# In the rounds with gate parts, the one-hot comparison is made plain on VectorE and weighed on ScalarE

## The chip, the cores and the metric

The kernel runs on one core of a Trainium2 chip. The metric is the device time of one execution in microseconds (us); lower is better. Engines are named as the profile names them: PE is TensorE (PEld its weight loads), DVE is VectorE, ACT is ScalarE, POOL is GpSimd, SP is SyncE. PEclk is the clock that PE was granted, as a share of 2.4 GHz.

## What is computed

Two graph layers over 6250 nodes of 256 features and 106250 edges. The second layer is the one that matters here. Its node features are h; each edge carries weights `iw` and `ow`:

```python
feat_in = h @ W_in + b_in
feat_out = h @ W_out + b_out
a_in = jax.ops.segment_sum(feat_in[src] * iw[:, None], dst, num_segments=N)
a_out = jax.ops.segment_sum(feat_out[dst] * ow[:, None], src, num_segments=N)
a = jnp.concatenate((a_in, a_out), axis=1)
xi = a @ W_x2i + b_x2i
hh = h @ W_h2h
i_i, i_n = jnp.split(xi, 2, axis=1)
h_i, h_n = jnp.split(hh, 2, axis=1)
input_gate = jax.nn.sigmoid(i_i + h_i)
new_gate = jnp.tanh(i_n + h_n)
h = new_gate + input_gate * (h - new_gate)
```

The kernel sums rows of x1 (the first layer's result) over the edges first, and multiplies the sums with folded weights `m_in`, `m_out`, `m_h` afterwards.

## The kernel before, in words

Nodes lie in 49 blocks of 128, edges in 928 tiles of 128 records (`srt`, one record of 8 words per edge: SLOC is the place of the destination in its block, WIN the weight `iw`). Four tiles (U = 4) are a group, four groups (R = 4) a round, and there are 58 rounds.

The sum `a_in` of one group goes through five steps:
- POOL gathers 4 x 128 rows of x1 into `rows_buf` with four indirect DMAs (L526). It waits until DVE has put the indices (`idx_stage`), and until PE has used the rows of the group four places earlier.
- DVE makes four weighted one-hot matrices `onehot_w` (`in_hot`, L1454): 1 where iota equals the edge's place, times the edge's weight, both in one instruction per tile. This is done one group ahead: at its step for group g, DVE makes the matrices of group g+1. `in_hot` waits until PE is done with group g-1, whose buffer it writes.
- PE multiplies one-hot and rows into two banks of PSUM (`in_group`, L947, 8 matmul records for 4 tiles). It waits for the one-hots, for the rows and for the adds that empty its banks.
- DVE adds the two banks of group g-2 to the accumulator `acc` (`add1`, L1442), after `in_hot` of group g+1. PE's group g needs these adds.
- DVE puts the indices for the group four places on (`in_index`, L1175).

The order on each engine is written out by hand in Python; each engine runs its own list and they meet in counting semaphores (`scaled` for the one-hots, `sums` for PE's groups, `added` for the adds, `got` for the rows).

Rounds 0 to 38 also carry the sums of `a_out`. Rounds 39 to 55 are the rounds with parts: beside the four groups, three node blocks go through the part of the gates that depends on `a_out` and x1. In such a round c counts these blocks (0, 1, 2) and r the groups (0 to 3):
- PE transposes block c after group r = c (`part_turns`, L966 and L968), and multiplies it after group r = c+1 (`part_gates`, L976, 8 matmuls of 512 columns).
- ACT copies the transposed block out of PSUM (`take_part`, L701) and, one block or more ahead, the sums to be transposed (`take_sum`, L696).
- DVE turns the product into a row of the part (`part_made`, L1474 to L1480, five instructions) in its step r = c+2: block 0 at r = 2, block 1 at r = 3, block 2 at r = 0 of the next round.
- SP writes it to memory and loads the next x1.

Round 55 has only one block. Rounds 56 and 57 have none. Behind them comes the final stage (L1010, L1019, L1547 and others), which finishes the gates and the layer norm. Semaphore `made` counts the parts made, `turns`, `copied` and `gates` the steps between.

Of the kernel before, what the change touches and what calls it, by code (L numbers as in the profile page):

```python
# [5 lines left out]
P = 128  # L6
N, E, D, MUL = 6250, 106250, 256, 64
NB = -(-N // P)
# [21 lines left out]
U = 4  # L30
R = 4
UT = U * R
# [59 lines left out]
def build(nc, x, src_t, dst_t, attr_t, iw_t, ow_t, emb, w_big, fc1, fc2,  # L92
          gamma, beta, w_in_t, b_in, w_out_t, b_out, w_x2i, b_x2i, w_h2h, out):
    with ExitStack() as ctx:
# [3 lines left out]
        def sem(name):  # L98
            return ctx.enter_context(nc.semaphore(name))
# [161 lines left out]
        qs = {n: sem(f"s_q_{n}") for n in ("hot", "sums", "added", "zero")}  # L261
        s_sum_ps, s_sq, s_sq_ps, s_mean = sem("s_sum_ps"), sem("s_sq"), sem("s_sq_ps"), sem("s_mean")
        s_bnv, s_bnsd, s_bn, s_bn_ps, s_bn_t = (sem(n) for n in ("s_bnv", "s_bnsd", "s_bn", "s_bn_ps", "s_bn_t"))
        s_vec, s_ready = sem("s_vec"), sem("s_ready")
        pt = {n: sem(f"s_part_{n}") for n in ("sum", "turns", "copied", "gates", "made")}
        pt_load, pt_out = ([sem(f"s_part_{n}{j}") for j in range(3)] for n in ("load", "out"))
# [318 lines left out]
        def _(act):  # L585
# [114 lines left out]
                act.wait_ge(pt["gates"], b + 1)  # L700
                nc.scalar.copy(part_t[c], ps[4 + c % 2][:, :]).then_inc(pt["copied"], 1)  # L701

            def part_round(j, parts, sums, following):
                for r in range(R):
                    if 0 < r <= parts:
                        take_part(3 * j + r - 1, r - 1)
                    if sums and r < 2:
                        take_sum(3 * j + r + 1, r + 1)
                    if following and r == R - 1:
                        take_sum(3 * j + 3, 0)  # L710
# [7 lines left out]
            act.wait_ge(qs["added"], 2 * LAG + PAIRS)  # L718
            for c in range(3):
                take_sum(c, c)  # L720
            part_round(0, 3, False, True)
            with act.Fori(1, NB // 3) as j:
                part_round(j, 3, True, True)
            part_round(NB // 3, 1, False, False)


            for c in range(3):
# [300 lines left out]
        def _(dve):  # L1028
# [425 lines left out]
                    ins = V.tensor_scalar(onehot_w[:, r % 2, u, :], iota_row[:, :], loc, w, ALU.is_equal, ALU.mult)  # L1454
                ins.then_inc(k1["scaled"], 1)

            def in_group(i, r, blocks):
                in_hot(i + (r + 1) // R, (r + 1) % R)
                for n in range(2):
                    add1(blocks[2 * r + n], 2 * r + n, LAG + 2 * R * i + 2 * r + n)  # L1460

# [49 lines left out]
            def in_part_round(i, made):  # L1511
                blocks = load_blocks(2 * R * i, 2 * R)
                for r in range(R):
                    in_group(i, r, blocks)
                    in_index(i, r)
                    if r in made:
                        part_made(*made[r])
# [34 lines left out]
            def weigh(b):  # L1552
                h = part_ring[b % RING][:, 2 * D:3 * D]
                dve.wait_ge(fin["less"], b + 1)
                V.tensor_tensor(h, h, gate[b % 4], ALU.mult).then_inc(fin["part"], 1)
# [88 lines left out]
```

## Time and profile before

| | us |
|---|---|
| median of 3 runs | 4158.25 |
| lowest and highest | 4152.37 and 4162.47 |
| the profiled execution's own time | 4164.85 |
| its span | 4163.1 |
| rounds 39 to 55 (from DVE's first step to PE's start of round 56) | 3552 to 3957 |
| rounds 56 and 57 with the last adds | 3957 to 4004.3 |
| final stage | 4004.3 to 4163 |

The profile shows one execution. A row of the timeline has the start of an instruction or of a run of like ones, the time from first start to last end, the engine, the line, the tensors written and read, the count, and in brackets how long the engine had been idle and what ended that. A row of the grouped views has count, busy time, mean duration and the idle time ahead. A row of the waits names who waited for whom, for how long in all, how often, and the longest.

### The profile page before, as it was taken

The page shows a single profiled execution, that of the slowest core. Times are in us where ns is not written, and L with a number is a line of the kernel's source. Part 1 is how long each engine was busy: PE and PEld are TensorE (multiplying, and loading weights), DVE is VectorE, ACT ScalarE, POOL GpSimd, SP SyncE. Part 2 cuts the span into 40 slices and gives each one's busy share as a digit, 9 for nine tenths or more (in the row PEclk, how much of TensorE's full clock was granted, in tenths as well). Part 3 has the DMA queues.
Part 4 walks back from the last instruction along what each step waited for, and adds up shares of the span by engine and source line. Part 5 has one row for each costly group of instructions (what it writes and reads, how often), then busy time and mean ns, then how long its engine had stood idle before and what let it go on. Part 6 is the DMA issues. An engine that isn't in the chain of part 4 may idle for free.

```text
span 4163.1 us, 74358 instructions
## 1 busy us (share of the span) xinstructions
PE 3054.4 (73%) x12374; PEld 2283.8 (55%) x12375; DVE 2871.8 (69%) x7811; ACT 1963.1 (47%) x5692; POOL 2934.4 (70%) x3106
## 2 busy tenths in 40 slices
PE   6567777777777677666666666659999989888876
PEld 2255555555555565554545545547777777555532
DVE  8589899999998765555555555546666666666657
ACT  8366666666666423333333333346666655111025
POOL 7577777777777417777777777777777777766644
PEclk9889999999999889888788788879999999999979
DMA  3144454333333492222222222248888888555535
GB/s 108 56 102 111 111 110 106 103 102 103 103 103 102 137 308 102 102 102 103 102 102 103 102 102 103 103 158 265 265 265 264 265 263 260 165 173 170 167 134 203
DMA packets 386340, 614.91 MB, mean 148 GB/s; under 512 B 180498, under 2 KB 206844, under 8 KB 386044
## 3 DMA queue, kind: packets, MB, share of 16 engines
q0 software_dynamic: 133632, 366.51, 28.1%
q1 hardware_dynamic: 252668, 247.96, 19.2%
q8 instruction: 13, 0.21, 0.0%
q14 instruction: 27, 0.22, 0.0%
HBM read 421.83 MB, written 192.40 MB: 148 GB/s over the span
## 4 chain that ended last, share of the span: by engine, by line
PE 24%; issue 22%; POOL 17%; DVE 14%; DMA 12%; DVEq 5%; ACT 4%; ACTq 1%; POOLq 1%; SPq 0%
POOL rows_buf L526 14%; DMA edge_rows<-rows_buf,idx_out 8%; PE ps L947 8%; PE ps L887 4%; PE ps L957 3%; PE ps L976 3%; DVE acc L1442 3%; POOL msg L477 2%; ACT rows_buf L659 2%; DMA rows_buf<-in_x,idx_stage 2%; DVE msg L1336 2%; DVE onehot_w L1454 2%; PE ps L872 2%; POOL edge_rows L560 1%; PE ps L821 1%
## 5 line engine op out<-in xcount | busy, mean ns | idle before, releaser
L526 POOL DMA_INDIRECT rows_buf<-in_x,idx_stage x928 | 908.7, 979 | 314.2 <-issue 275.0
L526 POOL DMA_INDIRECT rows_buf<-x_rows,idx_stage x928 | 883.3, 952 | 349.2 <-issue 236.5
L560 POOL DMA_INDIRECT edge_rows<-rows_buf,idx_out x928 | 917.2, 988 | 301.0 <-issue 198.8
L821 PE MATMUL ps<-rows_buf,onehot_w 128*128 128x256 f32 x1856 | 578.4, 393 | 359.8 <-DVE acc L1188 156.4
L659 ACT ACTIVATE rows_buf<-ps,srt 128x257 f32<-128x257 f32 x928 | 399.8, 476 | 797.4 <-PE ps L887 508.7
L628 ACT ACTIVATE msg<-rows_buf,srt 128x64 f32<-128x64 f32 x2088 | 523.8, 334 | 394.5 <-DMA rows_buf<-in_x,idx_stage 389.5
L947 PE MATMUL ps<-rows_buf,onehot_w 128*128 128x257 f32 x1856 | 482.3, 405 | 177.4 <-DVE acc L1442 177.4
L821 PEld LDWEIGHTS ps<-rows_buf,onehot_w 128*128 128x128 f32 x1856 | 335.3, 190 | 489.0 <-issue 257.8
L887 PE MATMUL ps<-acc,onehot 128*128 x1856 | 579.2, 468 | 3.1 <-ACT rows_buf L659 3.1
L823 PE MATMUL ps<-msg,onehot 128*128 128x256 f32 x1856 | 554.6, 380 | 0.0
L947 PEld LDWEIGHTS ps<-rows_buf,onehot_w 128*128 128x128 f32 x1856 | 357.5, 199 | 282.6 <-DVE acc L1442 222.0
L1454 DVE TENSOR_SCALAR onehot_w<-iota_row,srt 128x128 f32<-128x128 f32 x932 | 267.6, 364 | 325.9 <-PE ps L947 258.0
L872 PE MATMUL ps<-ident,loc_stage 128*128 128x128 f32 x928 | 180.8, 328 | 407.4 <-DVE loc_stage L1327 407.2
L887 PEld LDWEIGHTS ps<-acc,onehot 128*128 128x128 f32 x1856 | 427.7, 242 | 75.1 <-issue 3.8
L688 ACT ACTIVATE onehot<-iota_row,msg 128x128 f32<-128x128 f32 x928 | 296.4, 390 | 319.6 <-DMA msg<-edge_rows 270.3
L957 PE MATMUL ps<-msg,wbig 128*128 128x257 f32 x1856 | 432.8, 381 | 1.4 <-ACT wbig L690 1.2
L872 PEld LDWEIGHTS ps<-ident,loc_stage 128*128 128x128 f32 x928 | 118.4, 160 | 501.5 <-DVE loc_stage L1327 492.9
L957 PEld LDWEIGHTS ps<-msg,wbig 128*128 128x128 f32 x1856 | 349.8, 190 | 59.8 <-issue 9.0
L823 PEld LDWEIGHTS ps<-msg,onehot 128*128 128x128 f32 x1856 | 353.9, 191 | 50.2
L1365 DVE COPY rows_buf<-srt 128x4 f32 (+1 forms) x232 | 40.2, 173 | 437.5 <-DMA edge_rows<-rows_buf,idx_out 437.4
L1188 DVE TENSOR_TENSOR acc<-acc,ps 128x512 f32 x468 | 317.7, 679 | 4.9 <-PE ps L823 4.4
L633 ACT ACTIVATE onehot_w<-onehot,srt 128x128 f32<-128x128 f32 x928 | 292.9, 386 | 6.7 <-DVE onehot L1209 6.7
(245 smaller groups left out, 4274.1 us busy)
## 6 DMA issues: line engine op xcount, KB each, us to landing
msg<-edge_rows SPq DMA_DIRECT2D x232, 516.0 KB, 4.0
edge_rows<-prod SPq DMA_DIRECT2D x104, 258.0 KB, 6.6
gate_parts<-msg SPq DMA_DIRECT2D x49, 512.0 KB, 2.7
srt<-gate_parts SPq DMA_DIRECT2D x49, 512.0 KB, 6.4
rows_buf<-in_x,idx_stage POOLq DMA_INDIRECT x928
edge_rows<-rows_buf,idx_out POOLq DMA_INDIRECT x928, 2.5
rows_buf<-x_rows,idx_stage POOLq DMA_INDIRECT x928
srt<-rec_list SPq DMA_DIRECT2D x464, 8.0 KB
```

What stands on the lines that cost most here:

```text
L526: pool.indirect_dma_start(out=rows_buf[:, U * r + u, 0:width], out_offset=None, in_=table, in_offset=bass.IndirectOffsetOnAxis(ap=idx_stag ...
L560: pool.indirect_dma_start(out=rows_dram, out_offset=bass.IndirectOffsetOnAxis(ap=idx_out[:, r, u:u + 1], axis=0), in_=rows_buf[:, U * r + ...
L628: nc.scalar.activation(msg[:, r % 2, u, MUL * (m + 1):MUL * (m + 2)], rows_buf[:, U * r + u, 0:MUL], ACT.Copy, scale=cm)
L659: nc.scalar.activation(rows_buf[:, U * r + u, 0:XD], ps[2 + u][:, 0:XD], ACT.Copy, scale=w).then_inc(o["ready"], 1)
L821: pe.matmul(bank[:, 0:D], onehot_w[:, r % 2, u, :], rows_buf[:, U * r + u, 0:D], start=u % 2 == 0, stop=False, skip_group_check=True)
L823: ins = pe.matmul(bank[:, D:2 * D], onehot[:, r % 2, u, :], msg[:, r % 2, u, :], start=False, stop=u % 2 == 1, skip_group_check=True)
L872: ins = pe.transpose(ps[r % 2][:, P * u:P * u + P], loc_stage[:, r % 2, u:u + 1].to_broadcast([P, P]), ident[:, :])
L887: pe.matmul(ps[2 + u][:, 0:XD], onehot[:, r % 2, u, :], acc[:, bass.ds(AD * blocks[2 * r + u // 2], XD)], start=True, stop=True).then_inc( ...
L947: ins = pe.matmul(bank[:, 0:XD], onehot_w[:, r % 2, u, :], rows_buf[:, U * r + u, 0:XD], start=u % 2 == 0, stop=u % 2 == 1, skip_group_che ...
L957: ins = pe.matmul(bank[:, 0:XD], hot_out[:, n % 2, u, :], out_ring[n % 3][:, XR * u:XR * u + XD], start=u % 2 == 0, stop=u % 2 == 1, skip_ ...
L1188: V.tensor_tensor(to, to, ps[pair][:, :], ALU.add).then_inc(k0["added"], 1)
L1454: ins = V.tensor_scalar(onehot_w[:, r % 2, u, :], iota_row[:, :], loc, w, ALU.is_equal, ALU.mult)
```

## The change

For the groups from (39, 1) to (57, 3), written (round, r), the one-hot work is split. DVE makes the plain comparison for all four tiles of a group in one instruction of 128 x 512 elements into `onehot` (`in_flags`), still one group ahead, and ACT makes `onehot_w` from it with four instructions that multiply by the edge weight (`weigh`). DVE's comparison no longer waits for PE; it waits until ACT has read the buffer of the flags two groups earlier (`scaled`). The wait for PE is moved into `in_group`, ahead of the adds, and asks for group g-2 where `in_hot` asked for group g-1. On ACT, `weigh` of group r stands ahead of `take_part` and `take_sum` of the same r. In the rounds before 39 `in_hot` stays, and the new wait in `in_group` asks for less than `in_hot` has just waited for.

```diff
+        s_flags1 = sem("s_flags1")
...
+            def weigh(j, r):
+                i = j + PART0
+                act.wait_ge(s_flags1, R * j + r)
+                act.wait_ge(k["sums"], R * i + r + R - 1)
+                for u in range(U):
+                    w = srt[:, bass.ds(UT * i + U * r + u, 1), WIN]
+                    ins = nc.scalar.activation(onehot_w[:, r % 2, u, :], onehot[:, r % 2, u, :], ACT.Copy, scale=w)
+                ins.then_inc(k["scaled"], 1)
+
-            def part_round(j, parts, sums, following):
+            def part_round(j, parts, sums, following, first=0):
                 for r in range(R):
+                    if r >= first:
+                        weigh(j, r)
                     if 0 < r <= parts:
                         take_part(3 * j + r - 1, r - 1)
...
-            part_round(0, 3, False, True)
+            part_round(0, 3, False, True, 1)
...
+            with act.Fori(NB // 3 + 1, ROUNDS - PART0) as j:
+                part_round(j, 0, False, False)
...
-            def in_group(i, r, blocks):
-                in_hot(i + (r + 1) // R, (r + 1) % R)
+            def in_flags(i, r):
+                t = bass.ds(UT * i + U * r, U)
+                dve.wait_ge(k1["scaled"], R * i + r + 1)
+                V.tensor_tensor(onehot[:, r % 2, :, :], srt[:, t, SLOC:SLOC + 1].to_broadcast([P, U, P]),
+                                iota_row[:, :].unsqueeze(1).to_broadcast([P, U, P]), ALU.is_equal
+                                ).then_inc(s_flags1, 1)
+
+            def in_group(i, r, blocks, ahead=in_hot):
+                ahead(i + (r + 1) // R, (r + 1) % R)
+                dve.wait_ge(k1["sums"], R * i + r + R - 1)
                 for n in range(2):
                     add1(blocks[2 * r + n], 2 * r + n, LAG + 2 * R * i + 2 * r + n)
...
-                    in_group(i, r, blocks)
+                    in_group(i, r, blocks, in_flags)
```

DVE in round 55, step r = 1, before: the end of `part_made`, then `in_hot` of group r = 2, the two adds and the indices (the loop of rounds 40 to 54 has the same order with register work between).

```order
L1480 TENSOR_TENSOR msg<-msg 128x256 [waits s_dve]
L1454 TENSOR_SCALAR onehot_w<-iota_row,srt 128x128 [waits s_dve,s_sums_in]
L1454 TENSOR_SCALAR onehot_w<-iota_row,srt 128x128 x3
L1442 ISA [waits s_added_in]
L1442 TENSOR_TENSOR acc<-acc,ps 128x257
L1442 ISA [waits s_added_in]
L1442 TENSOR_TENSOR acc<-acc,ps 128x257
L1175 CAST idx_stage<-srt 128x4 [waits s_got_in1]
```

The same step after the change (lines are those of the changed kernel):

```order
L1504 TENSOR_TENSOR msg<-msg 128x256 [waits s_dve]
L1476 TENSOR_TENSOR onehot<-srt,iota_row 128x512 [waits s_dve,s_scaled_in]
L1458 ISA [waits s_added_in,s_sums_in]
L1458 TENSOR_TENSOR acc<-acc,ps 128x257
L1458 ISA [waits s_added_in]
L1458 TENSOR_TENSOR acc<-acc,ps 128x257
L1191 CAST idx_stage<-srt 128x4 [waits s_got_in1]
```

Four instructions have become one, the wait for `sums` has moved behind it onto the first add, and a wait for `scaled` stands where it was.

ACT in round 39 before, from the last copies of sums ahead of it:

```order
L696 COPY msg<-acc 128x257 [waits s_q_added]
L696 COPY msg<-acc 128x257 x2
L701 COPY wbig<-ps 128x512 [waits s_part_gates,s_part_turns] x2
L701 COPY prod<-ps 128x512 [waits s_part_gates,s_part_turns]
L696 COPY msg<-acc 128x257 [waits s_part_made]
```

The same place after the change:

```order
L697 COPY msg<-acc 128x257 x2
L712 ACTIVATE onehot_w<-onehot,srt 128x128 [waits s_sums_in,s_flags1]
L712 ACTIVATE onehot_w<-onehot,srt 128x128 x3
L702 COPY wbig<-ps 128x512 [waits s_part_gates,s_part_turns]
L712 ACTIVATE onehot_w<-onehot,srt 128x128 [waits s_sums_in,s_flags1]
L712 ACTIVATE onehot_w<-onehot,srt 128x128 x3
L702 COPY wbig<-ps 128x512 [waits s_part_gates,s_part_turns]
L712 ACTIVATE onehot_w<-onehot,srt 128x128 [waits s_sums_in,s_flags1]
L712 ACTIVATE onehot_w<-onehot,srt 128x128 x3
L702 COPY prod<-ps 128x512 [waits s_part_gates,s_part_turns]
L697 COPY msg<-acc 128x257 [waits s_part_made]
```

Four multiplications of group r now stand ahead of each copy of a transposed block, and queue behind the copy of the block before.

DVE in the rounds before 39, step r = 1, after the change:

```order
L1470 TENSOR_SCALAR onehot_w<-iota_row,srt 128x128 [waits s_sums_in]
L1470 TENSOR_SCALAR onehot_w<-iota_row,srt 128x128 x3
L1458 ISA [waits s_added_in,s_sums_in]
L1458 TENSOR_TENSOR acc<-acc,ps 128x257
L1458 ISA [waits s_added_in]
L1458 TENSOR_TENSOR acc<-acc,ps 128x257
L1191 CAST idx_stage<-srt 128x4 [waits s_got_in1]
```

Before, the same rows stood there, with `s_added_in` alone on the first add: the new wait rides on a row that was there.

## Rows read from the trace of the kernel before

**Rows 1.** Windows: us, busy time of each engine with counts, PEclk, DMA share, GB/s.

```profile
2790.00:3540.00 750.00, 679.95 (x3014) 563.25 (x3012) 487.16 (x1506) 450.93 (x1128) 568.00 (x598) 1.00 0.84 264
3552.00:3957.00 405.00, 333.78 (x1132) 207.15 (x1132) 257.83 (x726) 44.70 (x97) 264.72 (x278) 0.95 0.53 169
3957.00:4004.30 47.30, 26.38 (x64) 17.64 (x64) 16.60 (x56) 0.00 (x0) 18.32 (x20) 0.63 0.31 101
```

**Rows 2.** Waits in 3552 to 3957: total us, times, longest.

```profile
PE ps L947 <- DVE acc L1442: 73.2, 35, 5.4
```

**Rows 3.** Timeline of PE: groups (40, 1), (45, 1), (45, 2), (46, 0), (46, 1), (55, 1).

```profile
3582.62 3.28 PE L947 MATMUL ps<-rows_buf,onehot_w 128*128 128x257 f32 x8 [2.71 <-DVE acc L1442]
...
3703.58 2.00 PE L947 MATMUL ps<-rows_buf,onehot_w 128*128 128x257 f32 x8 [2.67 <-DVE acc L1442]
...
3709.29 1.90 PE L947 MATMUL ps<-rows_buf,onehot_w 128*128 128x257 f32 x8
...
3721.55 2.00 PE L947 MATMUL ps<-rows_buf,onehot_w 128*128 128x257 f32 x8 [1.31 <-DVE acc L1442]
...
3726.66 3.61 PE L947 MATMUL ps<-rows_buf,onehot_w 128*128 128x257 f32 x8 [2.67 <-DVE acc L1442]
...
3941.51 3.66 PE L947 MATMUL ps<-rows_buf,onehot_w 128*128 128x257 f32 x8 [2.35 <-DVE acc L1442]
```

**Rows 4.** Timeline of DVE in the same round, steps r = 0 and 1.

```profile
3719.46 1.21 DVE L1454 TENSOR_SCALAR onehot_w<-iota_row,srt 128x128 f32<-128x128 f32 x4 [2.19 <-issue]
3720.49 0.42 DVE L1442 TENSOR_TENSOR acc<-acc,ps 128x257 f32 x1
...
3721.49 0.68 DVE L1474 TENSOR_TENSOR msg<-ps,v_h 128x512 f32<-128x512 f32 x1
3722.09 0.41 DVE L1475 TENSOR_TENSOR msg<-msg,bn_a 128x256 f32<-128x256 f32 x1
...
3724.55 1.14 DVE L1454 TENSOR_SCALAR onehot_w<-iota_row,srt 128x128 f32<-128x128 f32 x4 [0.48 <-DVE msg L1480]
3725.61 0.41 DVE L1442 TENSOR_TENSOR acc<-acc,ps 128x257 f32 x1
```

**Rows 5.** Groups of instructions, shapes apart: shapes, count, busy us, mean ns, idle before.

```profile
L1209 DVE TENSOR_TENSOR onehot<-srt,iota_row 128x128 f32<-128x128 f32 x928 | 208.7, 287 | 5.8 <-PE ps L823 1.6
L1334 DVE TENSOR_TENSOR msg<-srt,msg 128x800 f32<-128x800 f32 x58 | 57.5, 992 | 0.0
L1341 DVE TENSOR_TENSOR msg<-srt 128x256 f32 x56 | 34.6, 617 | 0.0
L633 ACT ACTIVATE onehot_w<-onehot,srt 128x128 f32<-128x128 f32 x928 | 292.9, 386 | 6.7 <-DVE onehot L1209 6.7
```

**Rows 6.** Timeline of PE: group (39, 1), group (56, 0), group (57, 3), final stage's first.

```profile
3559.89 2.00 PE L947 MATMUL ps<-rows_buf,onehot_w 128*128 128x257 f32 x8 [1.26 <-DVE acc L1442]
...
3957.96 3.16 PE L947 MATMUL ps<-rows_buf,onehot_w 128*128 128x257 f32 x8 [2.41 <-DVE acc L1442]
...
3997.58 3.80 PE L947 MATMUL ps<-rows_buf,onehot_w 128*128 128x257 f32 x8 [2.46 <-DVE acc L1442]
...
4004.30 1.12 PE L1010 MATMUL ps<-ident,acc 128*128 128x128 f32 x4 [2.92 <-DVE acc L1442]
```

**Rows 7.** Timeline of DVE: the first of the four last adds.

```profile
4002.09 0.42 DVE L1442 TENSOR_TENSOR acc<-acc,ps 128x257 f32 x1 [4.49 <-PE ps L947]
```

**Rows 8.** Timeline of POOL: first gathers of groups (56, 1) and (57, 3), the last gather.

```profile
3945.99 0.94 POOL L526 DMA_INDIRECT rows_buf<-x_rows,idx_stage  x1 [1.73 <-PE ps L947]
...
3980.43 0.94 POOL L526 DMA_INDIRECT rows_buf<-x_rows,idx_stage  x1 [1.47 <-PE ps L947]
...
3984.19 0.95 POOL L526 DMA_INDIRECT rows_buf<-x_rows,idx_stage  x1 [0.30 <-issue]
```

**Rows 9.** Timeline, first layer: a group's last gather, DVE's step that waited for it.

```profile
909.36 1.02 POOL L526 DMA_INDIRECT rows_buf<-in_x,idx_stage  x1 [0.30 <-issue]
...
913.56 0.17 DVE L1175 CAST idx_stage<-srt 128x4 int32 x1 [0.52 <-DMA rows_buf<-in_x,idx_stage]
```

More of the change, by code:

```diff
@@ L701, in take_part @@
                 nc.scalar.copy(part_t[c], ps[4 + c % 2][:, :]).then_inc(pt["copied"], 1)
-            def part_round(j, parts, sums, following):
+            k = loops["in"]
+            def weigh(j, r):
[7 more added lines that the diff above has]
+            def part_round(j, parts, sums, following, first=0):
                 for r in range(R):
+                    if r >= first:
+                        weigh(j, r)
                     if 0 < r <= parts:
```

## Prediction

> **What bounds the kernel now.** I read the windows first, to see which engine is full in which stretch. In rounds 0 to 38 (2790 to 3540) POOL carries 598 gathers in 750 us, one per 1.254 us, which is its bare pitch (0.95 us and 0.30 us of issue), and DMA is at 0.84 [rows 1]. POOL sets the pace there and what DVE does is covered. In rounds 39 to 55 (3552 to 3957) no engine is full: PE 334 of 405 us, POOL 265 (278 gathers x 1.254 = 349 with issue), DVE 258, and ACT only 45 [rows 1]. So the pace is set by a chain across engines. The waits name it: PE stood 73.2 us in 35 waits for the adds of L1442 [rows 2], and 405 - 334 = 71 us is all its idle time. The timelines of PE and DVE show where in a round. PE waits twice: 1.31 us ahead of group r = 0 and 2.67 us ahead of r = 1 [rows 3]. Ahead of r = 2 and 3 it comes straight from a product of parts. Both times DVE had to finish a `part_made` before it could make the four one-hots and then the adds that PE waits for: one-hots at 3719.46, adds at 3720.49, PE at 3721.55; one-hots at 3724.55, adds at 3725.61, PE at 3726.66 [rows 3, 4]. The one-hots made there are for the next group. PE does not need them yet; they only stand ahead of the adds. From (45, 1) to (46, 1) a round takes 3726.66 - 3703.58 = 23.08 us at full clock, and the chain runs through both DVE steps.
>
> In rounds 56 and 57 the chain is tighter. `in_hot` for group g+1 waits for PE's group g-1, the adds come behind it, and PE's group g behind them, so PE and DVE take turns. Eight groups from 3957.96 end with 3997.58 + 3.80 [rows 6], the last gather starts at 3984.19 [rows 8], and PE is at 26 of 47 us and a clock of 0.63 [rows 1].
>
> **The DVE step gets shorter.** Removed: four comparisons, from whose start to the first add it is 1.03 to 1.06 us [rows 4]. Added: one comparison of 512 elements. The trace has this form (a `srt` column broadcast against iota) at 128 elements, 287 ns, and at 800, 992 ns [rows 5]: 1.05 ns an element, so 0.69 us at 512. The next instruction starts about 0.07 us before a DVE one ends (0.68 long, next after 0.61) [rows 4]. So 0.62 us, a saving of 0.43 us. Bounds: at the 128-element rate, 4 x 287 = 1.15 us, no saving; at the rate of the strided form L1341 (617 ns at 256), 1.23 us, a loss of 0.1 [rows 5]. I take 0.69, since the 800-element row has the same pattern and lies beyond 512.
>
> The saving lies on the path wherever PE waits for the adds: at r = 0 in rounds 40 to 55 and at r = 1 in rounds 39 to 55, 33 of the 35 waits of [rows 2]: 33 x 0.43 = **14.2 us**. At r = 2 and 3 the saving is covered by PE's own 3.4 us product.
>
> A rule of the Trainium skill speaks against this. It (VectorE: DVE Perf Modes, the perf-mode tier table and the errata) gives an fp32 `tensor_scalar` in SBUF twice the rate of `tensor_tensor`, with 58 cycles fixed. By its figures, as an estimate, four comparisons take 4 x 127 = 508 ns and the new one 594 ns; the step would grow by 0.09 us. The rows show the four at over 1 us, so I do not follow it.
>
> **The wait for PE goes back one group.** It only counts where PE has just run g-1 and has nothing else. At (39, 1) PE idled 1.26 us after (39, 0), which ran at half clock [rows 6]; the adds can now come during (39, 0), which gives 1.26 - 0.43 = **0.8 us** more. In the other rounds with parts the group before had long ended when DVE came.
>
> **Rounds 56 and 57.** DVE's adds for group g now need only PE's g-2, so PE can run g and g+1 back to back (2.0 us, 3.8 us at half clock). Late is then the gather: POOL's pitch for four is 4 x 1.254 = 5.02 us, against 5.7 us a group now. From the first gather of (56, 1) at 3945.99 [rows 8] POOL then runs without waits, and (57, 3) is six groups further: 3945.99 + 6 x 5.02 = 3976.1, against 3980.43 now [rows 8]. Its last gather ends 4.7 us later, 3980.8. Rows were seen by DVE 3.2 us after the end of a group's last gather (910.38 to 913.56) [rows 9]: 3984.0. PE at half clock 3.8 us, 3987.8; from PE's end to the last adds 0.7 us and 2.2 us to the final stage as now (4001.38, 4002.09, 4004.30) [rows 6, 7]: 3990.7. Against 4004.30 that is **13.6 us**. Bounds: with PE at full clock 1.8 us more; if POOL keeps its present start, 4.3 us less. The final stage's loads are released by DVE's last index step, which moves with the gathers, so it starts with the same lead.
>
> **What is added on ACT.** 75 groups x 4 multiplications; the same form takes 386 ns each and 1.26 us for four (292.9 us for 232 groups) [rows 5]. ACT is 11% busy there [rows 1], so it is covered if the order is right. With t = 0 at PE's start of r = 1, `weigh` for r = 3 stands behind the copy of block 1, whose transposes end by 3709.29, t = 5.7 [rows 3]; it is done at about t = 7.7, and PE wants it at 11.3. `weigh` for r = 0 stands behind the copies at t = 11.3 to 12.3, done at 13.8, wanted at 17.5. `weigh` for r = 1 has its flags at 16.5, done at 18, wanted at 22. DVE's new wait for `scaled` asks for these two steps earlier and is met by 7 us or more. The copies of blocks 1 and 2, which feed the products, have about 1.1 us to spare and nothing of `weigh` falls just ahead of them. Cost nothing; the margin is 3.6 us. In rounds 0 to 38 the new wait costs nothing either, as POOL sets the pace.
>
> **The clock.** Nine of the 33 groups ahead of which PE idled ran at half clock (3.28 us at (40, 1), the first, to 3.66 at (55, 1), the last; 3.61 at (46, 1) against 2.00 at (45, 1), after the same idle of 2.67 us) [rows 3]. Each costs 1.6 us on the path. All had idled 2.35 us or more. With 0.43 us less, the stretch ahead of r = 1 falls to 2.24 us. I take two drops fewer, **3.2 us**; the ends are none (14.4 us) and all 17 rounds (8 more, a loss of 12.9).
>
> **Sum.** 14.2 + 0.8 + 13.6 + 3.2 = 31.8 us. Against the profiled execution's 4164.85 that is 4133.1; it ran 6.6 us above the median of the runs, so for the median 4158.25 - 31.8 = **4126.5 us**.
>
> **The rivals.**
> - The clock holds throughout: the shorter idle stretches no longer let it fall. 28.6 + 14.4 = 43.0 us, 4115.3. For it: no drop after an idle stretch under 2.3 us in these rounds. Against it: the same 2.67 us led both ways, so the stretch alone does not decide. 0.17.
> - The clock falls in every round: 28.6 - 12.9 = 15.7 us, 4142.6. For it: a shorter round can fall in step with whatever decides. 0.10.
> - The new comparison is no shorter than the four. The 14.2 us go, and with them the clock's 3.2: 14.4 us, 4143.9; with L1341's rate 33 x 0.1 more, 4147. For it only the far row L1341; against it L1209 and L1334 [rows 5]. 0.06. The Trainium skill (VectorE: DVE Perf Modes, the perf-mode tier table) would end here.
> - The change does less than it says in rounds 56 and 57: something other than the turns with DVE holds PE's groups (the copies from POOL's start, the rows' landing), and only half of the 13.6 us comes: 4133. It lies in the forecast's range. 0.08.
> - Slower: ACT's order becomes the bound. `weigh` for r = 3 is queued behind the copy of block 1, PE's group r = 3 waits for it, and the product behind that. It decides once `weigh` is over 3.6 us later than worked out, and to eat the 1.9 us a round gained it must be 5.5 us late; at 7 us late it gives 17 x 1.5 = 25 us, 4184. For it: one queue, three waits a round. Against it: the margins above, and ACT's idle time. 0.04.
> - The forecast, two drops fewer or so: 0.55. Its own range is 4119 to 4135, two drops either way and 4 us for the sizes.
>
> The range reaches down to the clock that holds with a full-clock tail and the spread of a median (4110) and up to the comparison that is no shorter (4146). About 0.2% (8 us) is what a measurement of this kernel can tell from no change. Slower by more: 0.04, the last rival. Within: 0.03, half of the comparison's 0.06, for a clock that falls each round as well. Faster by more: 0.93.
>
> **What would show it.** Right: L1476 as one DVE instruction of 0.65 to 0.72 us, adds 0.6 us behind its start; PE's idle ahead of r = 0 and 1 at 0.9 and 2.2 us; a round at 22.2 us; L712 on ACT at 386 ns, with no PE wait for it; the last gather 4 us earlier against the start of round 56, PE's last groups 5 us apart, waiting for gathers, 3 us behind them. The number of groups over 3 us long tells the clock's part. Wrong: PE waiting for L712 (ACT), DVE's L1476 waiting for ACT, L1476 over 1 us, or PE's last groups still 5.7 us apart with DVE's adds named.

## The result, and the profile after

| | before | after |
|---|---|---|
| median of 4 runs each, us | 4159.92 | 4117.68 |
| lowest and highest | 4152.37 and 4162.47 | 4112.18 and 4121.98 |
| the profiled execution, its span | 4164.85, 4163.1 | 4121.98, 4120.2 |

The ratio is 0.9901, with a 95% interval of 0.9889 to 0.9913. The change gained 42.2 us. 31.8 us were forecast, with 4119 to 4135 as the forecast's own range, so it gained more than that.

The page of the kernel after gives its span and each engine's busy time:

```profile
span 4120.2 us, 74458 instructions
...
PE 3049.2 (74%) x12374; PEld 2281.7 (55%) x12375; DVE 2840.4 (69%) x7583; ACT 2055.9 (50%) x5992; POOL 2939.5 (71%) x3106
```

Windows of the kernel after, columns as in [rows 1]: rounds 0 to 38, rounds 39 to 55, rounds 56 and 57, final stage.

```profile
2790.00:3540.00 750.00, 678.05 (x3011) 561.85 (x3010) 489.86 (x1508) 451.67 (x1130) 567.94 (x597) 1.00 0.84 264
3549.00:3926.00 377.00, 334.00 (x1129) 205.44 (x1130) 228.46 (x519) 128.45 (x370) 269.09 (x275) 0.95 0.57 180
3926.00:3963.20 37.20, 22.84 (x69) 16.25 (x67) 13.51 (x35) 8.94 (x28) 22.19 (x23) 0.81 0.43 130
3963.20:4120.00 156.80, 108.65 (x294) 47.86 (x294) 112.92 (x259) 89.22 (x217) 69.27 (x98) 0.94 0.53 194
```

In rounds 39 to 55 PE does the same 334 us of work in 377 us where it took 405, at the same mean clock of 0.95. ACT went from 45 to 128 us. Rounds 0 to 38 are as they were.

Waits in 3549 to 3926 of the kernel after (total us, times, longest), to be held against [rows 2]:

```profile
PE ps L963 <- DVE acc L1458: 46.1, 33, 5.0
ACT onehot_w L712 <- DVE onehot L1476: 44.0, 34, 5.8
DVE onehot L1476 <- ACT onehot_w L712: 1.3, 1, 1.3
```

PE waits for DVE's adds as before, 46.1 us instead of 73.2. There is no row in which PE waits for ACT's one-hots (L712): ACT waits for DVE's flags and not the other way, but for one 1.3 us at the end.

Timeline of DVE in the kernel after, steps r = 0 and r = 1 of one round, which answer to [rows 4]:

```profile
3704.19 0.69 DVE L1476 TENSOR_TENSOR onehot<-srt,iota_row 128x512 f32<-128x512 f32 x1 [1.64 <-issue]
3704.80 0.41 DVE L1458 TENSOR_TENSOR acc<-acc,ps 128x257 f32 x1
...
3708.66 0.73 DVE L1476 TENSOR_TENSOR onehot<-srt,iota_row 128x512 f32<-128x512 f32 x1 [0.29 <-DVE msg L1504]
3709.32 0.41 DVE L1458 TENSOR_TENSOR acc<-acc,ps 128x257 f32 x1
```

The comparison takes 0.69 us and the first add starts 0.61 to 0.66 us after it, as worked out. But the stall ahead of it is shorter too: 1.64 us where it was 2.19 at r = 0, and 0.29 where it was 0.48 at r = 1. That was not in the forecast.

Timeline of PE in the kernel after: groups (39, 0) and (39, 1), then r = 1 of a round at full clock, r = 0 and r = 1 of the next, and (55, 1); [rows 3] and [rows 6] have those of before.

```profile
3550.86 3.67 PE L963 MATMUL ps<-rows_buf,onehot_w 128*128 128x257 f32 x8 [5.03 <-DVE acc L1458]
...
3554.82 1.90 PE L963 MATMUL ps<-rows_buf,onehot_w 128*128 128x257 f32 x8
...
3665.62 2.00 PE L963 MATMUL ps<-rows_buf,onehot_w 128*128 128x257 f32 x8 [2.03 <-DVE acc L1458]
...
3682.61 2.00 PE L963 MATMUL ps<-rows_buf,onehot_w 128*128 128x257 f32 x8 [0.33 <-DVE acc L1458]
...
3687.16 3.44 PE L963 MATMUL ps<-rows_buf,onehot_w 128*128 128x257 f32 x8 [2.11 <-DVE acc L1458]
...
3913.81 1.97 PE L963 MATMUL ps<-rows_buf,onehot_w 128*128 128x257 f32 x8 [2.09 <-DVE acc L1458]
```

PE idles 0.33 us ahead of r = 0 (1.31 before) and 2.1 ahead of r = 1 (2.67 before). From r = 1 to r = 1 a round takes 3687.16 - 3665.62 = 21.54 us at full clock instead of 23.08. Groups at half clock still come, (3687.16) is one: nine from round 40 to 55, as many as before. None of the nine is at half clock from end to end: they last 2.43 to 3.44 us, and the rest of the drop falls on the product behind them. From r = 1 to r = 2 it is 7.40 us for all nine and 5.71 for the others. So groups over 3 us, the sign that the prediction named for the clock, would count only four.

Timeline of PE in the kernel after, the end of rounds 56 and 57 and the final stage's first:

```profile
3946.82 3.67 PE L963 MATMUL ps<-rows_buf,onehot_w 128*128 128x257 f32 x8 [3.06 <-DMA rows_buf<-x_rows,idx_stage]
3951.83 2.00 PE L963 MATMUL ps<-rows_buf,onehot_w 128*128 128x257 f32 x8 [1.34 <-DMA rows_buf<-x_rows,idx_stage]
...
3956.80 3.43 PE L963 MATMUL ps<-rows_buf,onehot_w 128*128 128x257 f32 x8 [2.98 <-DMA rows_buf<-x_rows,idx_stage]
3963.16 0.65 PE L1026 MATMUL ps<-ident,acc 128*128 128x128 f32 x4 [2.93 <-DVE acc L1458]
```

The groups stand 5.0 us apart and wait for gathered rows. In the kernel before they waited for DVE's adds, 6.16 us apart in these two rows of its timeline (2.37 us of idle time and 3.8 at half clock):

```profile
3963.48 3.80 PE L947 MATMUL ps<-rows_buf,onehot_w 128*128 128x257 f32 x8 [2.37 <-DVE acc L1442]
3969.64 3.79 PE L947 MATMUL ps<-rows_buf,onehot_w 128*128 128x257 f32 x8 [2.37 <-DVE acc L1442]
```

Timeline of POOL in the kernel after: the first gather of (56, 1), counted back from the last, a stretched one, and the last.

```profile
3917.97 0.95 POOL L527 DMA_INDIRECT rows_buf<-x_rows,idx_stage  x1 [0.30 <-issue]
...
3920.48 1.41 POOL L527 DMA_INDIRECT rows_buf<-x_rows,idx_stage  x1 [0.30 <-issue]
...
3953.94 0.95 POOL L527 DMA_INDIRECT rows_buf<-x_rows,idx_stage  x1 [0.30 <-issue]
```

**Where the 42.9 us between the two spans came from**, by the starts of PE's groups:

| stretch | before | after | less | forecast |
|---|---|---|---|---|
| start to (39, 0) | 3553.98 | 3550.86 | 3.1 | 0 |
| A: (39, 0) to (55, 1) | 387.5 | 362.9 | 24.6 | 18.2 |
| B: (55, 1) to the final stage | 62.8 | 49.35 | 13.4 | 13.6 |
| final stage | 158.8 | 157.0 | 1.8 | 0 |

Of the first row 0.4 us are the shorter wait at (39, 0); the rest lies in code that is the same, and the kernels below reach (39, 0) anywhere from 3544.9 to 3548.1, among them one with the DVE code of before (3546.6).

### The profile page after: what moved, and what is told of

Same layout as the page of the kernel before. It is cut to its first block, busy times and chain, and to the rows that moved or that the text cites. A ratio compares the mean times of both kernels' runs of the same rounds, so it can differ in the third digit from the quotient of the medians.

```text
span 4120.2 us, 74458 instructions
## 1 busy us (share of the span) xinstructions
PE 3049.2 (74%) x12374; PEld 2281.7 (55%) x12375; DVE 2840.4 (69%) x7583; ACT 2055.9 (50%) x5992; POOL 2939.5 (71%) x3106
## 4 chain that ended last, share of the span: by engine, by line
PE 25%; issue 22%; POOL 18%; DVE 13%; DMA 11%; DVEq 4%; ACT 4%; POOLq 1%; ACTq 1%; SPq 0%
POOL rows_buf L527 15%; DMA edge_rows<-rows_buf,idx_out 8%; PE ps L963 7%; PE ps L903 4%; PE ps L973 3%; PE ps L992 3%; DVE acc L1458 3%; POOL msg L478 2%; PE ps L888 2%; ACT rows_buf L660 2%; DVE msg L1352 2%; DMA rows_buf<-in_x,idx_stage 1%; POOL edge_rows L561 1%; DVE onehot_w L1470 1%; PE ps L863 1%
## 5 line engine op out<-in xcount | busy, mean ns | idle before, releaser
L963 PE MATMUL ps<-rows_buf,onehot_w 128*128 128x257 f32 x1856 | 471.8, 398 | 143.2 <-DVE acc L1458 130.6
L1470 DVE TENSOR_SCALAR onehot_w<-iota_row,srt 128x128 f32<-128x128 f32 x628 | 181.3, 370 | 193.3 <-PE ps L963 172.9
```

The source lines that it names most:

```text
L963: ins = pe.matmul(bank[:, 0:XD], onehot_w[:, r % 2, u, :], rows_buf[:, U * r + u, 0:XD], start=u % 2 == 0, stop=u % 2 == 1, skip_group_che ...
```

## The experiments

The theory after the result had three parts. The step of DVE is shorter by its instructions and by the stall ahead of them; the moved wait lets rounds 56 and 57 be paced by the gathers; and what PE idles in a round decides how often its clock falls. For each run A and B are the stretches of the table above, and "halved" counts the groups wholly or partly at half clock (over 2.4 us long) at r = 0 or 1 in rounds 40 to 55 (nine before, nine after).

**The old wait back.** The new comparison and ACT's weighing stay; the wait for PE's last group is asked ahead of the comparison again.

```diff
             def in_flags(i, r):
                 t = bass.ds(UT * i + U * r, U)
                 dve.wait_ge(k1["scaled"], R * i + r + 1)
+                dve.wait_ge(k1["sums"], R * i + r + R - 1)
```

> The changed kernel, but DVE's comparison waits for PE's group g-1 again, as the weighted one-hots did. Theory (two separate gains: a shorter DVE step in the rounds with parts, and the moved wait in rounds 56 and 57 and at (39, 1)): the round at full clock stays at 21.5 us as in the changed kernel (before 23.1), the comparison's stall in issue ahead of r = 0 stays at 1.64 us if it comes from register work (and goes back to 2.19 us if it comes from the wait for PE); in rounds 56 and 57 a group of PE ends, then 0.3 + 0.6 + 1.1 us to the next, so at half clock 5.8 us a group and at full clock 4.0, and most of the 13.6 us there is lost. About 10 us slower than the changed kernel: 4128 (4123 to 4132), 0.993 of before. Rival (the moved wait is what gains in the rounds with parts too): back to 4150 or above.

Measured: 4124.62 us (4120.32 to 4127.3), ratio 0.992 (0.9906 to 0.9934). A 370.1, B 47.25, 11 halved. Timeline of PE in round 56 of this kernel:

```profile
3937.24 2.00 PE L963 MATMUL ps<-rows_buf,onehot_w 128*128 128x257 f32 x8 [1.83 <-DVE acc L1458]
3941.08 2.01 PE L963 MATMUL ps<-rows_buf,onehot_w 128*128 128x257 f32 x8 [1.83 <-DVE acc L1458]
```

PE and DVE take turns again, and still B is as short as with the moved wait. With the shorter step PE idles 1.83 us instead of 2.37, and the clock holds in seven of eight groups: 3.84 us a group instead of 6.16. All eight groups name DVE's adds and none the rows, so the end is set by these turns; the last gather ended at 3955.25, 2.7 us ahead of PE's last group (3957.98). The moved wait is not needed for the gain in rounds 56 and 57. The time lies in the expected range, but not for the expected reason, which was a loss in these two rounds. What it does give is 1.6 us at (39, 1). The rest of the 7.1 us that A lost is two more halved groups (3.4) and a stall of 1.72 and 0.38 us in place of 1.64 and 0.29 in each round (2.1).

**Four comparisons on DVE, plain.** The weighing stays on ACT.

```diff
-                V.tensor_tensor(onehot[:, r % 2, :, :], srt[:, t, SLOC:SLOC + 1].to_broadcast([P, U, P]),
-                                iota_row[:, :].unsqueeze(1).to_broadcast([P, U, P]), ALU.is_equal
-                                ).then_inc(s_flags1, 1)
+                for u in range(U):
+                    one = bass.ds(UT * i + U * r + u, 1)
+                    ins = V.tensor_tensor(onehot[:, r % 2, u:u + 1, :], srt[:, one, SLOC:SLOC + 1].to_broadcast([P, 1, P]),
+                                          iota_row[:, :].unsqueeze(1), ALU.is_equal)
+                ins.then_inc(s_flags1, 1)
```

> The changed kernel, but the comparison is four DVE instructions of 128x128 (one a tile) in place of one of 128x512. Theory (the step is worth its length wherever PE waits for the adds): four instructions of 287 ns take about 1.0 us from first start to the adds instead of 0.62, so 0.4 us more twice a round, 33 x 0.4 = 13 us, rounds of 22.4 us, rounds 56 and 57 unchanged as gathers set their pace: 4131 (4126 to 4136), 0.993 of before. The stall in issue ahead of r = 0 tells what shortened it: if it stays near 1.64 us it was the number of address registers ahead of the first instruction, if 2.2 us the number of instructions. Rival (taking the multiplication off DVE is all that counts, not the form of the comparison): no change from the changed kernel, 4118.

Measured: 4128.89 us (4124.69 to 4131.08), ratio 0.993 (0.9916 to 0.9943). A 374.9, B 48.0, 13 halved. Timeline of DVE in this kernel, step r = 0:

```profile
3707.06 0.90 DVE L1477 TENSOR_TENSOR onehot<-srt,iota_row 128x128 f32<-128x128 f32 x4 [1.64 <-issue]
3707.88 0.41 DVE L1458 TENSOR_TENSOR acc<-acc,ps 128x257 f32 x1
```

The stall is 1.64 us with four instructions as with one, so it isn't their number that shortened it. The adds come 0.82 us after the first comparison, not 0.61. A is 11.9 us longer than in the kernel after: 33 times 0.2 is 6.6, and four more halved groups are about the rest (6.8, which is 1.5 too much).

**The weight left out.** The kernel before, in which from round 39 on each one-hot is a comparison alone (its sums lack the edge weight there).

```diff
+            def in_plain(i, r):
...
+                    ins = V.tensor_scalar(onehot_w[:, r % 2, u, :], iota_row[:, :], loc, None, ALU.is_equal)
```

> The kernel before, but from round 39 on the one-hots are made without the edge weight: the same four tensor_scalar instructions on DVE with one per-partition operand in place of two (the weighing is left out). Nothing goes to ACT and every wait is as before. It measures what shortened the stall in issue ahead of DVE's step at r = 0 from 2.19 to 1.64 us. Theory (the second address worked out ahead of the first instruction): 1.6 to 1.7 us here too, and 0.3 to 0.4 us in place of 0.48 at r = 1. Rival (the form of the instruction or the wait for ACT in place of that for PE): 2.19 us stays. Time: 10 us or more under before if the stall goes, from it and from shorter instructions.

Measured: 4144.8 us in a single run, beside a median of 4157.8. A 378.2, B 60.4, 14 halved. Timeline of DVE, step r = 0, then the source view of the one-hots' line (ns, least, median, most) on DVE and on its sequencer DVEq:

```profile
3708.82 0.94 DVE L1461 TENSOR_SCALAR onehot_w<-iota_row,srt 128x128 f32<-128x128 f32 x4 [1.65 <-issue]
3709.61 0.41 DVE L1442 TENSOR_TENSOR acc<-acc,ps 128x257 f32 x1
```

```profile
L1461 DVE TENSOR_SCALAR onehot_w<-iota_row,srt x304: 267/282/492, 3544.3 to 3977.5; 128x128 f32<-128x128 f32 x152
L1461 DVEq FUSED_REGOPS  x272: 80/86/117, 3566.8 to 3977.3; - x136
```

The source view of the same line in the kernel before (3552 to 3957), and of the comparison in the kernel after:

```profile
L1454 DVEq FUSED_REGOPS  x488: 53/79/111, 3575.1 to 3956.5; - x163
L1454 DVE TENSOR_SCALAR onehot_w<-iota_row,srt x276: 328/345/589, 3551.9 to 3956.7; 128x128 f32<-128x128 f32 x138
```

```profile
L1476 DVE TENSOR_TENSOR onehot<-srt,iota_row x76: 682/693/764, 3549.2 to 3952.0; 128x512 f32<-128x512 f32 x76
L1476 DVEq FUSED_REGOPS  x68: 86/86/117, 3569.9 to 3951.9; - x68
```

The stall is the kernel after's, 1.65 us, with the instructions of the kernel before minus one operand and its multiplication. The comparison without the weight takes 282 ns instead of 345, and the adds come 0.79 us after its start, not 1.03.

The record of DVE's sequencer (DVEq) shows that the operand is less than half of the stall's 0.55 us. The step at r = 0 is the first behind the loop's branch, and in the stall the sequencer also loads the round's eight block numbers into registers (L1171, L1187 or L1188, `load_blocks`). Source view of that load in 3590 to 3920: before, last two rounds alone (the next run, which keeps the old one-hots here), weight left out, after.

```profile
L1171 DVEq TENSOR_LOAD <-block_dst x14: 801/826/1661, 3599.0 to 3909.3; - x14
L1188 DVEq TENSOR_LOAD <-block_dst x14: 599/602/606, 3589.9 to 3899.3; - x14
L1171 DVEq TENSOR_LOAD <-block_dst x15: 596/598/607, 3589.4 to 3917.0; - x15
L1187 DVEq TENSOR_LOAD <-block_dst x15: 594/597/609, 3590.4 to 3906.7; - x15
```

The whole stall, by the starts and ends of the sequencer's records (medians of rounds 41 to 54, us):

| part of the stall | before | last two rounds alone | weight left out | after |
|---|---|---|---|---|
| ahead of the load (branch, loop registers) | 0.74 | 0.63 | 0.52 | 0.51 |
| the load | 0.83 | 0.60 | 0.60 | 0.60 |
| behind the load (block, wait and operand registers) | 0.63 | 0.63 | 0.54 | 0.53 |
| in all | 2.20 | 1.87 | 1.65 | 1.64 |

The kernels of the first two columns have the same one-hots, with both operands and eight register records a group (488 for 61 groups before), and still differ by 0.33 us. So 0.33 of the 0.55 us go without an operand being taken away. The other 0.22 go with it: 0.10 behind the load, where the first two columns have two operand records ahead of the first instruction and the last two have one, and 0.11 ahead of the load. Why the branch and the load are slower in the kernel before was not found; with the extra matmuls on PE alone (below) they are as slow as before.

Round 55 is not in a loop that repeats. Its one-hot line has no register records, and there the operand costs nothing that can be seen: timeline of DVE at r = 0 and r = 1, before, then after.

```profile
3934.58 1.21 DVE L1454 TENSOR_SCALAR onehot_w<-iota_row,srt 128x128 f32<-128x128 f32 x4 [1.37 <-issue]
...
3939.34 1.22 DVE L1454 TENSOR_SCALAR onehot_w<-iota_row,srt 128x128 f32<-128x128 f32 x4 [0.15 <-DVE msg L1480]
```

```profile
3907.57 0.69 DVE L1476 TENSOR_TENSOR onehot<-srt,iota_row 128x512 f32<-128x512 f32 x1 [1.24 <-issue]
...
3912.07 0.69 DVE L1476 TENSOR_TENSOR onehot<-srt,iota_row 128x512 f32<-128x512 f32 x1
```

The 0.13 us between them lie ahead of the load; in the last-two-rounds kernel, with both operands, this stall is 1.26.

The tail of the kernel with the weight left out tells what the clock does there. Timeline of PE in its round 56:

```profile
3941.94 3.77 PE L947 MATMUL ps<-rows_buf,onehot_w 128*128 128x257 f32 x8 [2.06 <-DVE acc L1442]
```

With 2.02 to 2.06 us of idle time all eight groups were still over 2.6 us long (four of them over 3.4), and B stayed at 60.4. With 1.83 us (the run with the old wait) it fell to 47.25.

**The change in rounds 56 and 57 alone.** Rounds 39 to 55 keep the old one-hots; only the added wait for PE's group g-2, which asks for less than the one-hots have just waited for, stands there too.

```diff
-                    in_group(i, r, blocks, in_flags)
+                    in_group(i, r, blocks, ahead)
...
             with dve.Fori(PART0 + NB // 3 + 1, ROUNDS) as i:
-                in_part_round(i, {})
+                in_part_round(i, {}, in_flags)
```

> The change in rounds 56 and 57 alone; rounds 39 to 55 as before. Theory (the moved wait lets PE's groups follow the gathers there): 12 to 14 us of the whole gain, 4145 (4140 to 4149), 0.997 of before. Rival (the last two rounds gain only because the rounds with parts leave POOL further ahead): 4155 or above.

Measured: 4139.68 us (4136.54 to 4147.94), ratio 0.9956 (0.9942 to 0.997). A 386.0, B 48.55, 11 halved. Timeline of PE in round 57:

```profile
3959.91 3.37 PE L964 MATMUL ps<-rows_buf,onehot_w 128*128 128x257 f32 x8 [2.85 <-DMA rows_buf<-x_rows,idx_stage]
```

B falls by 14.2 us, as in the whole change. A falls by 1.6 us only, but by two things that cancel: the stall at r = 0 is 0.33 us shorter (the table above; a round at full clock takes 22.82 us, not 23.1), some 5 us in all, and two more groups are halved. The 18 us between the medians are more than these stretches have, and more than the 9 to 18 us that were expected. Between the two profiled executions the rest (8.6 us) lies ahead of (39, 0), where the code is the same.

**Work for PE in its idle time.** Four matmuls whose result nobody reads (1.9 us) ahead of r = 1, into a bank of PSUM that is free there; in the kernel after, and in the kernel before.

```diff
                     if r < parts:
                         part_turns(3 * j + r, r, j)
+                    if r == 0:
+                        for _ in range(4):
+                            pe.matmul(ps[5][:, 0:D], m_in[:, 0, 0:P], m_in[:, 0, 0:D], start=True, stop=True)
```

In the kernel after:

> The changed kernel, with four extra matmuls of 256 columns on PE (about 1.75 us at full clock, 8 records) into a free bank behind the transposes of block 0 in every round with parts; their result is used nowhere. They fill most of the 2.08 us in which PE waits ahead of r = 1. Theory (nine of the seventeen groups at r = 1 run at half clock because PE idled just before, at 1.68 us each, on the path): no group is over 2.1 us any more, rounds all at 21.5 us, 15 us faster than the changed kernel: 4103 (4098 to 4108), 0.986 of before. Rival (the long groups are not the idle stretch's doing, or are hidden): 4118, or up to 17 x 0.3 us slower where the extra work runs into the adds.

Measured: 4102.56 us (4099.78 to 4107.18), ratio 0.9871 (0.9856 to 0.9887). A 349.5, B 46.6, none halved. Timeline of PE, and the window of A:

```profile
3697.62 2.00 PE L963 MATMUL ps<-rows_buf,onehot_w 128*128 128x257 f32 x8 [0.33 <-DVE acc L1461]
...
3699.89 1.89 PE L1005 MATMUL ps<-m_in 128*128 128x256 f32 x8
3702.09 2.00 PE L963 MATMUL ps<-rows_buf,onehot_w 128*128 128x257 f32 x8 [0.30 <-DVE acc L1461]
```

```profile
3545.80:3895.30 349.50, 338.79 (x1236) 214.95 (x1236) 220.84 (x502) 123.98 (x357) 256.47 (x264) 1.00 0.61 188
```

In the kernel before:

> The kernel before with nothing but the four unused matmuls on PE behind the transposes of block 0, in rounds 39 to 55. It measures what the half-clock groups cost before the change. Theory: the eight at r = 1 go to 2.0 us, 8 x 1.6 = 13 us: 4145 (4140 to 4150), 0.997 of before; the round stays at 23.1 us, as the extra 1.75 us lie in a wait of 2.67 us. Rival (the clock's loss before the change was hidden): 4158.

Measured: 4144.58 us (4142.18 to 4147.97), ratio 0.9966 (0.9954 to 0.9978). A 376.3, B 63.6, one halved.

The clock stays at 1.00 once PE has something to do. The medians are 15.1 us lower in the kernel after and 14.1 in the kernel before, each against the kernel without the matmuls; A alone is 13.4 and 11.2 lower. The timeline puts a halved group at 1.69 us (from r = 1 to r = 2 5.71 us at full clock, 7.40 with a halved group). So in the rounds with parts the change and the clock are two separate gains: with the clock held there on both sides, the change is worth 4144.58 - 4102.56 = 42.0 us. In rounds 56 and 57 they are not separate, since part of what the change gains there is the clock.

**The adds ahead of the one-hot work.** In the rounds with parts DVE makes the adds that PE waits for first; in the kernel after, and in the kernel before, with nothing moved to ACT.

```diff
-                ahead(i + (r + 1) // R, (r + 1) % R)
+                if ahead is in_hot:
+                    ahead(i + (r + 1) // R, (r + 1) % R)
                 dve.wait_ge(k1["sums"], R * i + r + R - 1)
                 for n in range(2):
                     add1(blocks[2 * r + n], 2 * r + n, LAG + 2 * R * i + 2 * r + n)
+                if ahead is not in_hot:
+                    ahead(i + (r + 1) // R, (r + 1) % R)
```

> The changed kernel, but in the rounds from 39 on DVE makes the two adds of a group first and the comparison for the next group behind them. Theory (what counts is how much DVE work lies between the end of part_made and the adds): the comparison leaves the path ahead of r = 1 (0.62 us) and stays on it once, between the adds of r = 0 and part_made of block 2, so rounds of 20.9 us at full clock, 17 x 0.62 = 10.5 us faster than the changed kernel if POOL's 20.05 us a round and its stretched gathers leave room: 4108 (4103 to 4113), 0.988 of before. The adds' own stall in issue may take the comparison's place. Rival (ACT's multiplications, made later by 1.1 us, become what PE waits for): 4118 or more, with PE waiting for ACT.

Measured: 4103.19 us (4099.46 to 4106.95), ratio 0.9867 (0.9852 to 0.9882). A 349.9, B 49.3, 5 halved. In the kernel before, with `in_hot` behind the adds and the wait for PE's group g-2 ahead of them:

> The kernel before (weighted one-hots on DVE, nothing on ACT), but from round 39 on DVE makes the two adds of a group first, with the wait for PE's group g-2, and the one-hots of the next group behind them. Theory (the gain comes from what stands between part_made and the adds, and ACT is only one way to shorten it): the one-hots leave the path ahead of r = 0 and stay on it once, ahead of part_made of block 2, so a round saves 1.03 us and the longer stall in issue ahead of the one-hots (2.19 to about 1.7 us), 21.6 us at full clock as in the changed kernel; in rounds 56 and 57 the gathers set the pace as well. 4117 (4109 to 4125), 0.990 of before: the whole gain of the change without ACT. Rival (the one-hots have to leave DVE): at most half of the gain, 4138 or above.

Measured: 4117.64 us (4113.33 to 4119.89), ratio 0.99 (0.9885 to 0.9916). A 366.8, B 45.45, 10 halved. Timeline of DVE in this second kernel, steps r = 0 and 1, and of PE in its round 57:

```profile
3700.58 0.42 DVE L1442 TENSOR_TENSOR acc<-acc,ps 128x257 f32 x1 [1.81 <-issue]
...
3701.53 1.12 DVE L1454 TENSOR_SCALAR onehot_w<-iota_row,srt 128x128 f32<-128x128 f32 x4
...
3705.72 0.42 DVE L1442 TENSOR_TENSOR acc<-acc,ps 128x257 f32 x1 [0.37 <-DVE msg L1484]
```

```profile
3943.61 3.79 PE L947 MATMUL ps<-rows_buf,onehot_w 128*128 128x257 f32 x8 [2.04 <-DMA rows_buf<-x_rows,idx_stage]
```

The order, with that wait, gives the whole gain of the change, with no instruction on ACT. It gives it in another place. Between the adds of r = 0 and those of r = 1 the one-hots stand in either order: 5.14 us here, 5.12 in [rows 4], 4.52 in the kernel after. So the order takes away the wait ahead of r = 0 (1.31 us) and leaves 2.65 us at r = 1, while the change shortens both. B, with the old comparison behind the adds and the moved wait, is as short as in any run. So in rounds 56 and 57 the shorter comparison with the old wait is enough, and so are the moved wait and the order with the old comparison; the moved wait by itself was not tried.

**Adds first and the extra matmuls together.** In the kernel after, and in the kernel before with nothing moved to ACT; the edits are the two above.

> The changed kernel with both edits: adds ahead of the comparison, and the four unused matmuls on PE behind the transposes of block 0. Theory (both hold by themselves and the clock's part is what is left of the half-clock groups): the five groups over 2.1 us at r = 1 in the kernel with the adds first go to 2.0 us, 5 x 1.68 = 8 us less: 4095 (4090 to 4100), 0.985 of before. If POOL's own 20.05 us a round with its stretched gathers is reached, less than that. Rival (the extra matmuls now run into the adds, which come earlier): 4103 or above.

Measured: 4101.17 us (4096.06 to 4102.5), ratio 0.9859 (0.9844 to 0.9874). A 343.2, B 52.7, none halved. Without ACT:

> The kernel before with the adds ahead of the one-hots from round 39 on (nothing on ACT) and the four unused matmuls on PE behind the transposes of block 0. Its parent without them has 11 groups at r = 1 over 2.1 us. Theory (the gain is the adds' place and the clock, ACT does not matter): 9 to 11 x 1.6 us less than its parent's 4117.6: 4102 (4097 to 4108), 0.986 of before, as fast as the changed kernel with the same matmuls. Rival (without ACT, DVE or POOL is the bound once the clock holds): 4110 or above.

Measured: 4102.4 us (4101.92 to 4106.55), ratio 0.9868 (0.9853 to 0.9883). A 352.3, B 47.0, none halved. Waits of POOL in 3549 to 3890 of the first of these two:

```profile
POOL rows_buf L527 <- issue: 69.8, 229, 0.3
...
POOL rows_buf L527 <- PE ps L963: 4.9, 16, 0.3
```

A fell by 6.3 us against the kernel with the matmuls alone, and B rose by 6.1. POOL never stood longer than its 0.3 us between two gathers, so it had no spare time to run ahead with, and the last gather came when it came. Four versions beat the kernel after (4101.17, 4102.4, 4102.56, 4103.19) and end together. POOL's waits show the bound for this one and for the changed kernel with the adds first, where POOL never stood longer than 0.3 us either. In the two others POOL still paused for up to 2.1 us in these rounds, so there the bound in rounds 39 to 55 is another one, the chain of PE and DVE (21.5 and 21.7 us a round), and their common end is not explained by POOL alone. Their intervals overlap; which of them is best can't be told.

## Why the prediction came out as it did

**Direction and range: held.** 4117.68 lies in 4110 to 4146. It missed the forecast's own 4119 to 4135. The rival whose clock holds throughout comes nearest with 4115.3, but the clock did not hold; the gain has another source.

**The DVE term, "a saving of 0.43 us", "33 x 0.43 = 14.2 us": mis-sized.** The duration of the new comparison was right (0.69 us; adds 0.61 to 0.66 later against 0.62). What failed is that only the time from the comparison's start was counted and the stalls ahead of it, 2.19 and 0.48 us in [rows 4], were taken as fixed, though the first of them ends in issue of the very instruction that is replaced. They fell by 0.55 and 0.19 us. A step pair saves 1.54 us, not 0.86. From (39, 1) to (55, 1) it is 3941.51 - 3559.89 = 381.6 us before [rows 3, 6] and 3913.81 - 3554.82 = 359.0 after, 22.6 less with one halved group more among them, so some 24 us for this term. The kernel with the weight left out has both stalls shorter with nothing moved to ACT. But at r = 0 only 0.22 of the 0.55 us go with the operand; the other 0.33 lie in the branch and the load at the head of the round, and why these were slow before stays open.

**The Trainium skill's rule against the change: rightly not followed, and read too narrowly.** Four `tensor_scalar` took over 1 us to the adds where its tier table (VectorE: DVE Perf Modes), with the 58 cycles of the errata section, makes it 0.51, as an estimate. The prediction read that section by half: it also says that the measured fixed term is about 150 cycles and not 58. With that term the four would take about 0.90 us, as an estimate, so the page does not speak against the change. For the new comparison the section gives (512 + 151) / 0.96 = 691 ns, and there the trace agrees: a median of 693.

**(39, 1), 0.8 us beside its 0.43: low.** The distance from (39, 0) fell from 5.91 to 3.96 us, 1.95 in all. PE's wait is gone there; its transposes in between also ran faster.

**The clock, 3.2 us: not there.** Nine halved groups before, nine after. The idle stretch fell to 2.1 us, further than the 2.24 expected, and the "no drop under 2.3 us" of the rival on the clock didn't hold. Its price, 1.6 us a group, did (1.69 from r = 1 to r = 2).

**Rounds 56 and 57, 13.6 us: right in size (13.4) and in what bounds them, wrong in what brought it.** The groups are paced by gathers, wait for rows and end as forecast, but the sizes cancel, which is luck: the gathers lose 2.1 us to stretched ones, while they start 4.2 us behind (55, 1) and not 4.5, the rows are there 1.9 us after the last gather's end (3954.89 to 3956.80) and not 3.2, and PE's last group takes 3.43 us and not 3.8. And the moved wait is not what it hangs on: the shorter comparison does it too, by way of the clock and by turns of DVE and PE.

**ACT's additions at no cost, the new wait in rounds 0 to 38 at no cost: right.** No wait of PE names L712 in the kernel after, and rounds 0 to 38 are unchanged. The margin is small in rounds 56 and 57: in three of the other kernels with the weighing on ACT single groups there do wait 1.4 to 1.6 us for L712. The rival by ACT's order didn't come.

Left over are 3.1 us ahead of (39, 0), mostly spread, and 1.8 us in the final stage, of which its first four records at full clock (1.12 us before, 0.65 after) are 0.5. The rest of that was not tried.

## What to carry to other kernels

Price an instruction that is replaced from the end of the one before it, with the stall that stands ahead of it in the trace, and look up in the sequencer's records what that stall is made of before you give it a cause. Before work is moved to another engine, ask whether it has to stand ahead of what the other engine waits for: putting the adds first gained as much. Look up early which engine is next (here POOL, some 55 us below the time before), since every gain beyond that is given back.

## What the hardware showed that was not expected

- Behind a loop's branch DVE stood 1.64 to 2.20 us in issue, and most of it was no operand: 0.60 us (0.83 in the kernel before) for the load of the round's block registers, 0.51 to 0.74 ahead of it and 0.53 to 0.63 behind it. A second per-partition scalar operand whose address depends on the loop went with 0.22 us of this, and behind a settled instruction with 0.10 (0.48 against 0.38). Where the address is fixed it went with none.
- How often PE's clock falls did not follow the length of its idle stretch. Idle times ahead of r = 1 and halved groups: 2.67 us, 9 and 11; 2.65 us, 10; 2.31 us, 14; 2.29 us, 13; 2.24 us, 5; 2.1 us, 9 and 11; 0.3 to 0.9 us, none at r = 1. In rounds 56 and 57, 1.83 us of idle time a group halved one of eight, 2.02 to 2.06 us all eight at least in part.
- Gathers that take 0.95 us take 1.25 to 1.5 now and then when POOL pauses little: from 3549 on one of 299 before, 18 of 297 in the kernel after, 39 of 295 in the changed kernel with the adds first. The cause stays open.
